# First attention: one product of probabilities and values, and one eviction, for the two tiles of a sequence

## The chip, the cores and the metric

The kernel runs on one core of one Trainium2 chip. Its engines work side by side and wait for each other by semaphores: TensorE (PE: matrix products; its weight loads are listed as PEld), VectorE (DVE), ScalarE (ACT), GpSimd (POOL) and SyncE (SP: DMA queue). Products land in PSUM, eight banks of 512 float32 columns on 128 partitions. The metric is the time of one execution on the device in microseconds (us), and lower is better. Before the change it was 1980.27 us, the median of three runs (1976.81 to 1982.54).

## The reference

The program is two transformer layers: an attention and a quantised feed-forward layer, then grouped attention and a linear layer, each with a residual and a layer norm. The change touches only the first attention (8 sequences of 256 tokens, 32 heads, latent keys and values of width 64):

```python
q = (rmsnorm(x @ q_a_w) @ q_b_w)               # 32 heads of 128 + 64
scores = (q_nope @ k_nope + rope(q_pe) @ rope(k_pe)) * 192 ** -0.5
scores = where(topk_mask & causal, scores, -inf)
attn = softmax(scores)
out = einsum('bhqk,bhkd->bqhd', attn, v)       # probabilities times values
x = layernorm(x + out.reshape(b, s, H * VD) @ o_w)
```

## The kernel before

The 2048 tokens are 16 tiles of 128 (`NT`), two tiles to a sequence. The heads are taken in 8 chunks of 4 (`NC`, `HC`). One chunk on one tile is a step `i`, 128 steps in all (`N`), and `t = i % 16`. `j = i % 2` is the place of the tile in its sequence: the first tile (`j` 0) sees one block of 128 keys, the second (`j` 1) two. The up-projection of the values and the output matrix are folded per chunk into one matrix (`Woh`, `Wol`, its high and low part), so probabilities are multiplied with the 64-wide latent itself (`latk`).

Every engine runs one loop over turns, written out by hand. There is no scheduler: an engine does its steps in the order of the source. Turn `i` on TensorE holds `scores(i)`, now and then a fold of the next chunk's weights (`tensor_fold_q` in turns 3 and 5 of 16, `tensor_fold_o` in 9 and 11), `p_transpose(i-2)` (L411), `q_transpose(i+1)` (L383), `q_project(i+2)` (L373 to L377), `o_project(i-3)` (L436 to L438) and `attend(i-2)` (L423). I call a turn even or odd by its `i`. An even turn has the cheap scores (L399, one key block), an odd turn the dear ones (L395 to L397, two key blocks).

`attend` multiplies latents with transposed probabilities `pT`. Its weights are 128x64: heads 0 and 1 go to PSUM partitions 0 to 63, heads 2 and 3 to 64 to 127, into the left half of bank 7 (`OB`). Then ScalarE copies that half to `oTh` (L878), VectorE takes the rest `oTl` (L1256), and one turn later `o_project` multiplies both with the folded output matrix into bank 0 (`MISC`). VectorE adds that bank to `X` (L1267; in the last chunk L1117, followed by the statistics of the layer norm, L1127 to L1129, with GpSimd's L1556, and the normalising L1271). Bank 7 is used twice in a turn: the second key block of `p_transpose` is written there too (`PTB + 1`), so `p_transpose` waits in its middle for the semaphore `oT`, and so does `attend` of a first tile.

On VectorE a turn is `mask_and_max(i)` (L1246), folds (L1082), `divide` (L1252; GpSimd multiplies, L1582), `normalise`, `q_transposed(i+1)` (qT L1234 or qTl L1231), `rotate(i+2)` (L1223, L1224), `o_project` (L1267) and `attended(i-2)` (L1256). In turns 0 to 8 it also does the last sequence's top-k search (L1105, L1107). On ScalarE a turn is folds (L785), `p_transposed(i-2)` (pT L874), `q_transposed` (qTh L860, odd steps only), `q_latent(i+2)` (L853), `exps(i)` (L867) and `attended(i-2)` (L878). After the last turn every engine passes `attention_done`, where it waits for all steps, before the feed-forward layer begins.

Of the kernel before, what the change touches and what calls it, by code (L numbers as in the profile page):

```python
# [17 lines left out]
P = 128  # L18
# [50 lines left out]
def build_in(nc, ctx, a, out):  # L69
# [3 lines left out]
    def sem(name):  # L73
        if name not in sems:
            sems[name] = ctx.enter_context(nc.semaphore(name))
        return sems[name]

    def sb(stack, name, shape, dt=F32):
        return stack.enter_context(nc.sbuf_tensor(name, shape, dt))
# [79 lines left out]
    nmax = [sb(work, f"nmax{i}", [P, HC]) for i in range(3)]  # L159
    psum_ = [sb(work, f"psum{i}", [P, HC]) for i in range(3)]  # L160
    rsum = [sb(work, f"rsum{i}", [P, HC]) for i in range(3)]
    oTh = [sb(work, f"oTh{i}", [P, 2, P], F32R) for i in range(2)]
    oTl = [sb(work, f"oTl{i}", [P, 2, P], F32R) for i in range(2)]
    work.close()
    attn.close()

# [88 lines left out]
    def attention_done(eng):  # L255
        eng.wait_ge(sem("oproj"), N)
        eng.wait_ge(sem("attn_normed"), NT)
        eng.wait_ge(sem("pT"), N)
        eng.wait_ge(sem("oT"), N)
        eng.wait_ge(sem("prob"), N)  # L260

    def ffn_done(eng):
# [99 lines left out]
    def tensor_attention():  # L362
# [39 lines left out]
        def p_transpose(i):  # L402
            j = i % 2
            pe.wait_ge(sem("prob"), i + 1)
            if i >= 1:
                pe.wait_ge(sem("pT"), i)
            for blk in range(j + 1):
                if blk == 1:
                    pe.wait_ge(sem("oT"), i)
                for s, h in enumerate(ORDER):  # L410
                    m = pe.transpose(PS[:, PTB + blk, s * P:(s + 1) * P],  # L411
                                     prob[i % 3][:, h, blk * P:(blk + 1) * P], ident[:])
            m.then_inc(sem("ptrans"), 1)

        def attend(i):
            t = i % NT
            b, j = divmod(t, 2)
            pe.wait_ge(sem("pT"), i + 1)
            if i >= 1 and not j:
                pe.wait_ge(sem("oT"), i)  # L420
            for blk in range(j + 1):
                for odd in range(2):
                    m = pe.matmul(PS[KVR * odd:KVR * (odd + 1), OB, 0:2 * P], latk[:, 2 * b + blk, 0:KVR],  # L423
                                  pT[i % 2][:, blk, 2 * P * odd:2 * P * (odd + 1)], start=(blk == 0), stop=(blk == j))
            m.then_inc(sem("pv"), 1)

        def o_project(i, misc_free):
            c, t = divmod(i, NT)
            w = c % 2
            pe.wait_ge(sem("oT"), i + 1)  # L430
            if t == 0:
                pe.wait_ge(sem("fold_o"), 2 * c + 2)
            if misc_free:
                pe.wait_ge(*misc_free)
            for q in range(2):
                pe.matmul(PS[:, MISC, :], oTh[i % 2][:, q, :], Woh[w][:, q, :], start=(q == 0), stop=False)  # L436
                pe.matmul(PS[:, MISC, :], oTh[i % 2][:, q, :], Wol[w][:, q, :], start=False, stop=False)  # L437
                m = pe.matmul(PS[:, MISC, :], oTl[i % 2][:, q, :], Woh[w][:, q, :], start=False, stop=(q == 1))  # L438
            m.then_inc(sem("oproj"), 1)

        misc_free = (sem("fold_o"), 2)
        for i in range(2):
            q_project(i)
        q_transpose(0)
        for i in range(N + 4):
            c, t = divmod(i, NT)
            if i < N:
                scores(i)
            if c + 1 < NC:
                if t in (3, 5):  # L450
                    tensor_fold_q(c + 1, t // 4, misc_free)
                    misc_free = (sem("fold_q"), 2 * (c + 1) + t // 4 + 1)
                if t in (9, 11):
                    tensor_fold_o(c + 1, t // 10, misc_free)
                    misc_free = (sem("fold_o"), 2 * (c + 1) + t // 10 + 1)
            if 2 <= i < N + 2:
                p_transpose(i - 2)
            if i + 1 < N:
                q_transpose(i + 1)
            if i + 2 < N:  # L460
                q_project(i + 2)
            if 3 <= i < N + 3:
                o_project(i - 3, misc_free if i < 4 or t in (3, 5, 9, 11) else None)
                if i - 3 < (NC - 1) * NT:
                    misc_free = (sem("acc"), i - 2)
                else:
                    misc_free = (sem("attn_added"), (i - 3) % NT + 1)
            if 2 <= i < N + 2:
                attend(i - 2)
        attention_done(pe)  # L470

# [377 lines left out]
    def scalar_attention():  # L849

        def q_latent(i):
            act.wait_ge(sem("r2"), i + 1)
            act.activation(qtok[i % 2][:, :, 0:KVR], PS[:, QB + i % 2, 0:256].rearrange("p (h n) -> p h n", h=HC),  # L853
                           ACT.Copy).then_inc(sem("q_abs"), 1)

        def q_transposed(i):
            if i % 2 == 0:
                return
            act.wait_ge(sem("qtrans"), i + 1)
            act.activation(qTh[:], PS[:, QTB, :].rearrange("p (h n) -> p h n", h=HC), ACT.Copy).then_inc(sem("qTh"), 1)  # L860

        def exps(i):
            nk = P * (i % 2 + 1)
            act.wait_ge(sem("masked"), i + 1)
            for h in range(HC):
                p = prob[i % 3][:, h, 0:nk]
                ins = act.activation(p, p, ACT.Exp, bias=nmax[i % 3][:, h:h + 1], scale=-1.0,  # L867
                                     accum_out=psum_[i % 3][:, h:h + 1])
            ins.then_inc(sem("exp"), 1)

        def p_transposed(i):
            j = i % 2
            act.wait_ge(sem("ptrans"), i + 1)
            act.activation(pT[i % 2][:, 0:j + 1, :], PS[:, PTB:PTB + j + 1, :], ACT.Copy).then_inc(sem("pT"), 1)  # L874

        def attended(i):
            act.wait_ge(sem("pv"), i + 1)
            act.activation(oTh[i % 2][:], PS[:, OB, 0:2 * P].rearrange("p (a n) -> p a n", a=2),  # L878
                           ACT.Copy).then_inc(sem("oTh"), 1)

        for i in range(2):
            q_latent(i)
        for i in range(N + 4):
            c, t = divmod(i, NT)
            if c + 1 < NC:
                if t in (3, 5):
                    scalar_fold_q(c + 1, t // 4)
                if t == 7:
                    scalar_fold_pe(c + 1)
                if t in (9, 11):  # L890
                    scalar_fold_o(c + 1, t // 10)
            if 2 <= i < N + 2:
                p_transposed(i - 2)
            if i + 1 < N:
                q_transposed(i + 1)
            if i + 2 < N:
                q_latent(i + 2)
            if i < N:
                exps(i)
            if 2 <= i < N + 2:  # L900
                attended(i - 2)
        attention_done(act)

    def scalar_ffn():
# [310 lines left out]
    def vector_attention():  # L1215
# [37 lines left out]

        def attended(i):
            dve.wait_ge(sem("oTh"), i + 1)
            dve.tensor_tensor(oTl[i % 2][:], PS[:, OB, 0:2 * P].rearrange("p (a n) -> p a n", a=2),  # L1256
                              oTh[i % 2][:].bitcast(F32), ALU.subtract).then_inc(sem("oT"), 1)

        def o_project(i):
            c, t = divmod(i, NT)  # L1260
# [14 lines left out]
            rotate(i)  # L1275
        q_transposed(0)
        topk_left = list(range(TOPK_STEPS))
        for i in range(N + 4):
            c, t = divmod(i, NT)
            if i < N:  # L1280
                mask_and_max(i)
                for n in topk_left[2 * i:2 * i + 2]:
                    vector_topk(B - 1, n)
            if c + 1 < NC:
                if t in (3, 5):
                    vector_fold_q(c + 1, t // 4)
                if t == 7:
                    vector_fold_pe(c + 1)
                if t in (9, 11):
                    vector_fold_o(c + 1, t // 10)  # L1290
            if 1 <= i <= N:
                divide(i - 1)
            done = i - 4 - (NC - 1) * NT
            if 0 <= done < NT:
                normalise(done)
            if i + 1 < N:
                q_transposed(i + 1)
            if i + 2 < N:
                rotate(i + 2)
            if 3 <= i < N + 3:  # L1300
                o_project(i - 3)
            if 2 <= i < N + 2:
                attended(i - 2)
        attention_done(dve)

    order = [u for m in range(FM) for u in (m, FM + m, 2 * FM + m)]
# [265 lines left out]
    def gpsimd_attention():  # L1572
# [10 lines left out]

        for i in range(2):
            rotate(i)
        for i in range(N + 4):
            if 1 <= i <= N:
                divide(i - 1)
            if i + 2 < N:
                rotate(i + 2)  # L1590
            if (NC - 1) * NT + 3 <= i < N + 3:
                gpsimd_rstd(i - 3 - (NC - 1) * NT)
        attention_done(pool)

    def gpsimd_ffn():
# [291 lines left out]
```

## Time and profile before

| | us |
|---|---|
| median of 3 runs | 1980.27 |
| the profiled execution's own time | 1971.37 |
| its span, first to last instruction | 1970.1 |
| PE busy in the span | 1816.1 |
| DVE busy | 1331.8 |
| ACT busy | 932.4 |
| POOL busy | 484.2 |
| mean granted TensorE clock | 0.970 |

The profile was taken in one execution. The busy times are averages over four stages of very different kinds. The attention loop that is changed lies between about 288 and 1083 us of the span. Starts and lengths in the rows further below are in microseconds, and lengths in lists of groups are in nanoseconds where the row says so. The ends of products on PE are modelled, so the distance from one start to the next, or from one end to the next, says more than a length.

### The profile page before, as it was taken

How to read it: one execution, taken by the hardware profiler on the slowest of the kernel's cores; microseconds unless marked ns; L12 is line 12 of the kernel's file. 1: busy time of each engine (PE TensorE's matmuls, PEld its weight loads, DVE VectorE, ACT ScalarE, POOL GpSimd, SP SyncE). 2: the span in 40 equal slices, each digit the busy share in tenths (PEclk: the TensorE clock that was granted, in tenths of full speed). 3: DMA queues.
4: the chain of work that ended last, by engine and by line, in shares of the span. 5: the costliest groups of instructions: out<-in, count | busy, mean ns of one | idle time of the engine just before them, and what ended most of it. 6: DMA issues, size and time to landing. Idle time of an engine off the chain costs nothing.

```text
span 1970.1 us, 28505 instructions
## 1 busy us (share of the span) xinstructions
PE 1816.1 (92%) x9920; PEld 1326.8 (67%) x9920; DVE 1331.8 (68%) x3813; ACT 932.4 (47%) x2448; POOL 484.2 (25%) x435
## 2 busy tenths in 40 slices
PE   7989878999999999999998789899968999999986
PEld 6878766777778777777776556777745555555442
DVE  2887877666666666666688897787855565656652
ACT  2323224556666555655554664455423444344441
POOL 0000002333333333333344331020220122212222
PEclk9999989999999999999999999899978999999998
DMA  5000012101010101010000340000013221122200
GB/s 181 24 22 12 11 53 77 44 1 43 1 44 1 43 1 44 1 62 1 1 1 1 105 134 1 1 1 1 0 43 89 54 55 30 45 60 55 61 13 16
DMA packets 47572, 70.66 MB, mean 36 GB/s; under 512 B 7682, under 2 KB 28195, under 8 KB 47429
## 3 DMA queue, kind: packets, MB, share of 16 engines
q1 hardware_dynamic: 47428, 68.84, 12.0%
q8 instruction: 80, 1.31, 0.3%
q14 instruction: 64, 0.52, 0.1%
HBM read 45.19 MB, written 4.23 MB: 25 GB/s over the span
## 4 chain that ended last, share of the span: by engine, by line
PE 63%; DVE 13%; issue 3%; ACT 3%; POOL 1%; DMA 1%; SPq 1%; DVEq 0%; POOLq 0%; ACTq 0%
PE PS L423 5%; PE PS L411 4%; PE PS L399 3%; PE PS L690 3%; PE PS L711 3%; PE PS L720 3%; PE PS L437 3%; PE PS L436 3%; PE PS L438 3%; PE PS L383 3%; PE PS L679 3%; PE PS L615 3%; PE PS L658 3%; PE PS L501 2%; PE PS L395 2%
## 5 line engine op out<-in xcount | busy, mean ns | idle before, releaser
L1582 POOL TENSOR_TENSOR prob<-prob,rsum 128x512 f32<-128x512 f32 (+1 forms) x128 | 190.5, 1489 | 422.5 <-DVE rsum L1252 422.5
L867 ACT ACTIVATE prob<-prob,nmax 128x128 f32<-128x128 f32 (+1 forms) x512 | 225.2, 444 | 0.0
L1474 DVE TENSOR_REDUCE gmax<-PS 128x2 f32<-128x512 f32 x256 | 164.4, 684 | 73.0 <-PE PS L658 73.0
L1033 ACT ACTIVATE gp<-PS 128x512 f32<-128x512 f32 x256 | 138.7, 595 | 120.6 <-PE PS L679 120.4
L1556 POOL TENSOR_TENSOR rstd<-stat,minus_half 128x1 f32<-128x1 f32 x64 | 36.2, 565 | 648.7 <-DVE stat L1129 648.7
L501 PE MATMUL PS<-x1h,ints 128*128 128x512 f32 x352 | 152.3, 433 | 28.3 <-DVE x1l L1315 11.3
L1246 DVE CUSTOM_DVE_ANT_0 prob<-PS,mask 128x128 f32<-128x128 f32 (+1 forms) x512 | 151.8, 353 | 5.7 <-PE PS L399 1.8
L1256 DVE TENSOR_TENSOR oTl<-PS,oTh 128x256 fp32r<-128x256 f32 x128 | 54.4, 425 | 141.7 <-ACT oTh L878 141.7
L874 ACT ACTIVATE pT<-PS 128x512 f32<-128x512 f32 (+1 forms) x128 | 104.0, 813 | 91.1 <-PE PS L411 91.1
L853 ACT ACTIVATE qtok<-PS 128x256 f32<-128x256 f32 x128 | 49.3, 385 | 203.0 <-DVE r L1224 203.0
L502 PE MATMUL PS<-x1l,ints 128*128 128x512 f32 x352 | 143.4, 407 | 0.0
L501 PEld LDWEIGHTS PS<-x1h,ints 128*128 128x128 f32 x352 | 68.5, 195 | 75.5 <-DVE half L1340 16.6
L287 PE MATMUL PS<-XT,wq_i 128*128 128x128 f32 x1024 | 119.0, 276 | 0.0
L287 PEld LDWEIGHTS PS<-XT,wq_i 128*128 128x128 f32 x1024 | 117.4, 192 | 1.7
L1267 DVE TENSOR_TENSOR X<-X,PS 128x512 f32<-128x512 f32 x112 | 77.0, 688 | 61.2 <-PE PS L438 61.2
L423 PE MATMUL PS<-pT,latk 128*64 128x256 f32 x768 | 111.2, 396 | 0.2 <-ACT pT L874 0.2
L679 PE MATMUL PS<-qs,ks 128*128 128x512 f32 x256 | 104.3, 488 | 6.7 <-DMA qs<-mlo 6.7
L411 PE MATMUL PS<-ident,prob 128*128 128x128 f32 x768 | 106.9, 274 | 3.6 <-DVE oTl L1256 3.6
L1576 POOL TENSOR_TENSOR qtok<-r 128x256 f32<-128x256 f32 x128 | 93.8, 733 | 63.0 <-DVE r L1224 63.0
L436 PE MATMUL PS<-Woh,oTh 128*128 128x512 f32 x256 | 101.9, 398 | 5.3 <-DVE Wl L1082 2.8
L1562 POOL TENSOR_SCALAR X<-X,mv,rstd 128x512 f32<-128x512 f32 x48 | 100.4, 2093 | 5.0
L437 PE MATMUL PS<-Wol,oTh 128*128 128x512 f32 x256 | 101.2, 395 | 0.0
(195 smaller groups left out, 4488.0 us busy)
## 6 DMA issues: line engine op xcount, KB each, us to landing
wt_o<-in_o_w SPq DMA_DIRECT2D x8, 1024.0 KB, 8.0
qs<-qhi SPq DMA_DIRECT2D x64, 128.0 KB, 2.3
packed<-in_qpack SPq DMA_DIRECT2D x33, 128.0 KB, 2.1
packed<-zeros SPq DMA_DIRECT2D x33, 128.0 KB, 3.0
XT<-in_xT SPq DMA_DIRECT2D x8, 512.0 KB, 3.8
wq_i<-in_wq_i SPq DMA_DIRECT2D x4, 1024.0 KB, 11.1
wt_qn<-in_qnT SPq DMA_DIRECT2D x8, 512.0 KB, 3.6
X<-in_x SPq DMA_DIRECT2D x4, 1024.0 KB, 8.8
```

Source lines behind the costliest of these rows:

```text
L287: m = pe.matmul(PS[:, 1 + n % 2, h * P:(h + 1) * P], wq_i[:, k, (4 * g + h) * ID:(4 * g + h + 1) * ID], XT[b % 2][:, k, P:S], start=(k == ...
L411: m = pe.transpose(PS[:, PTB + blk, s * P:(s + 1) * P], prob[i % 3][:, h, blk * P:(blk + 1) * P], ident[:])
L423: m = pe.matmul(PS[KVR * odd:KVR * (odd + 1), OB, 0:2 * P], latk[:, 2 * b + blk, 0:KVR], pT[i % 2][:, blk, 2 * P * odd:2 * P * (odd + 1)], ...
L436: pe.matmul(PS[:, MISC, :], oTh[i % 2][:, q, :], Woh[w][:, q, :], start=(q == 0), stop=False)
L437: pe.matmul(PS[:, MISC, :], oTh[i % 2][:, q, :], Wol[w][:, q, :], start=False, stop=False)
L501: pe.matmul(PS[:, YB + k, :], ints[:, kind, m, k, :], x1h[:, k, :], start=True, stop=False)
L502: pe.matmul(PS[:, YB + k, :], ints[:, kind, m, k, :], x1l[:, k, :], start=False, stop=True).then_inc(sem("y"), 1)
L679: pe.matmul(PS[:, GT + blk, :], ks[b % 2][:, h // 2, h % 2, blk * P:(blk + 1) * P], qs[b % 2][:, h // 2, :, j * P:(j + 1) * P], start=True ...
L867: ins = act.activation(p, p, ACT.Exp, bias=nmax[i % 3][:, h:h + 1], scale=-1.0, accum_out=psum_[i % 3][:, h:h + 1])
L1246: ins = dve.tensor_tensor_reduce(prob[i % 3][:, h, 0:nk], bank[:, h, 0:nk], mask, -QSCALE, 3.0e38, ALU.add, ALU.min, nmax[i % 3][:, h:h + 1])
L1474: dve.tensor_reduce(gmax[t % 2][:, :, p2, g], PS[:, GS + a_, :].rearrange("p (h n) -> p h n", h=2), AX.X, ALU.max, negate=True).then_inc(s ...
L1582: pool.tensor_tensor(p, p, rsum[i % 3][:].unsqueeze(2).broadcast_to([P, HC, nk]), ALU.mult).then_inc(sem("prob"), 1)
```

## The change

`attend` of both tiles of a sequence now stands in the odd turn. The first tile's result goes to the left half of bank 7 and the second tile's to the right half. One ScalarE copy and one VectorE subtraction of 512 columns take both, and `oTh` and `oTl` are twice as large. `o_project` comes one turn later (`i-4`), and its wait for the bank `MISC` is now always written out. The folds move from odd turns (3, 5, 7, 9, 11) to even ones (4, 6, 8, 10, 12), and the loops have one turn more. The semaphores `pv`, `oTh` and `oT` count sequences now, half as many. The middle wait of `p_transpose` asks for the pair before.

```diff
@@ tensor_attention
             for blk in range(j + 1):
-                if blk == 1:
-                    pe.wait_ge(sem("oT"), i)
+                if blk == 1 and i >= 2:
+                    pe.wait_ge(sem("oT"), i // 2)
...
         def attend(i):
-            pe.wait_ge(sem("pT"), i + 1)
-            if i >= 1 and not j:
-                pe.wait_ge(sem("oT"), i)
+            if not j:
+                pe.wait_ge(sem("pT"), i + 2)
             for blk in range(j + 1):
                 for odd in range(2):
-                    m = pe.matmul(PS[KVR * odd:KVR * (odd + 1), OB, 0:2 * P], latk[:, 2 * b + blk, 0:KVR],
+                    m = pe.matmul(PS[KVR * odd:KVR * (odd + 1), OB, 2 * P * j:2 * P * (j + 1)], latk[:, 2 * b + blk, 0:KVR],
                                   pT[i % 2][:, blk, 2 * P * odd:2 * P * (odd + 1)], start=(blk == 0), stop=(blk == j))
-            m.then_inc(sem("pv"), 1)
+            if j:
+                m.then_inc(sem("pv"), 1)
...
-            pe.wait_ge(sem("oT"), i + 1)
+            pe.wait_ge(sem("oT"), i // 2 + 1)
...
-        for i in range(N + 4):
+        for i in range(N + 5):
...
-                if t in (3, 5):
-                    tensor_fold_q(c + 1, t // 4, misc_free)
+                if t in (4, 6):
+                    tensor_fold_q(c + 1, t // 6, misc_free)
...
-            if 3 <= i < N + 3:
-                o_project(i - 3, misc_free if i < 4 or t in (3, 5, 9, 11) else None)
+            if 4 <= i < N + 4:
+                o_project(i - 4, misc_free)
...
-            if 2 <= i < N + 2:
+            if 2 <= i < N + 2 and i % 2:
+                attend(i - 3)
                 attend(i - 2)
@@ scalar_attention
-            act.activation(oTh[i % 2][:], PS[:, OB, 0:2 * P].rearrange("p (a n) -> p a n", a=2),
-                           ACT.Copy).then_inc(sem("oTh"), 1)
+            act.activation(oTh[i % 2][:].rearrange("p j a n -> p (j a n)"), PS[:, OB, :], ACT.Copy).then_inc(sem("oTh"), 1)
...
-            if 2 <= i < N + 2:
-                attended(i - 2)
+            if 2 <= i < N + 2 and i % 2:
+                attended(i // 2 - 1)
@@ vector_attention
-            dve.tensor_tensor(oTl[i % 2][:], PS[:, OB, 0:2 * P].rearrange("p (a n) -> p a n", a=2),
-                              oTh[i % 2][:].bitcast(F32), ALU.subtract).then_inc(sem("oT"), 1)
+            hi, lo = (o[i % 2][:].rearrange("p j a n -> p (j a n)") for o in (oTh, oTl))
+            dve.tensor_tensor(lo, PS[:, OB, :], hi.bitcast(F32), ALU.subtract).then_inc(sem("oT"), 1)
...
-            if 3 <= i < N + 3:
-                o_project(i - 3)
-            if 2 <= i < N + 2:
-                attended(i - 2)
+            if 4 <= i < N + 4:
+                o_project(i - 4)
+            if 2 <= i < N + 2 and i % 2:
+                attended(i // 2 - 1)
```

ScalarE's and VectorE's folds move with TensorE's, and GpSimd's `gpsimd_rstd` comes one turn later.

On TensorE, this is the end of an even turn and the start of the odd one behind it, before: output projection, `attend` of a first tile (64 columns of weights), scores of a second tile.

```order
L436 MATMUL PS<-Woh,oTh 128x512
L437 MATMUL PS<-Wol,oTh 128x512
L438 MATMUL PS<-Woh,oTl 128x512
L423 MATMUL PS<-pT,latk 64x256 x2
L395 MATMUL PS<-kTh,qTh 128x256
L396 MATMUL PS<-kTl,qTh 128x256
L397 MATMUL PS<-kTh,qTl 128x256
```

The same place now (o_project's lines are one further down):

```order
L437 MATMUL PS<-Woh,oTh 128x512
L438 MATMUL PS<-Wol,oTh 128x512
L439 MATMUL PS<-Woh,oTl 128x512
L395 MATMUL PS<-kTh,qTh 128x256
L396 MATMUL PS<-kTl,qTh 128x256
L397 MATMUL PS<-kTh,qTl 128x256
```

The two products of 64-column weights are gone from between them. Here is the end of an odd turn on TensorE, before:

```order
L437 MATMUL PS<-Wol,oTh 128x512
L438 MATMUL PS<-Woh,oTl 128x512
L423 MATMUL PS<-pT,latk 64x256 x4
L399 MATMUL PS<-kT,qT 128x128 x4
L411 MATMUL PS<-ident,prob 128x128 x4
```

And now:

```order
L438 MATMUL PS<-Wol,oTh 128x512
L439 MATMUL PS<-Woh,oTl 128x512
L422 MATMUL PS<-pT,latk 64x256 x6
L399 MATMUL PS<-kT,qT 128x128 x4
L411 MATMUL PS<-ident,prob 128x128 x4
```

The two products stand with the other four, in one run of six. On VectorE, this is the end of an even turn before, where the remainder `oTl` stands between the adding to X and the next mask:

```order
L1223 TENSOR_TENSOR r<-PS,rc 128x256
L1224 TENSOR_TENSOR r<-PS,rs 128x256
L1267 TENSOR_TENSOR X<-X,PS 128x512
L1256 TENSOR_TENSOR oTl<-PS,oTh 128x256
L1246 ISA prob,nmax<-PS,mask 128x256
```

And now:

```order
L1235 COPY qT<-PS 128x512
L1224 TENSOR_TENSOR r<-PS,rc 128x256
L1225 TENSOR_TENSOR r<-PS,rs 128x256
L1268 TENSOR_TENSOR X<-X,PS 128x512
L1258 TENSOR_TENSOR oTl<-PS,oTh 128x512
L1247 ISA prob,nmax<-PS,mask 128x128
```

This second piece is the end of an odd turn, the only one that still has `oTl`, now of 512 columns. In an even turn X is followed by the mask at once.

## Rows read from the trace of the kernel before

**Rows 1.** One stretch of the loop: us, busy us of each engine, PEclk, DMA share, GB/s

```profile
360.00:1059.00 699.00, 699.00 (x4444) 544.82 (x4443) 462.10 (x1702) 417.71 (x1375) 260.61 (x242) 1.00 0.06 20
```

**Rows 2.** Waits from 361 to 1058: waiter, released by, us in total, times, longest

```profile
PEld PS L423 <- issue: 42.2, 116, 0.4
PEld PS L395 <- issue: 22.3, 58, 0.4
PEld PS L399 <- issue: 21.9, 57, 0.4
...
PEld PS L411 <- issue: 10.6, 13, 0.8
```

**Rows 3.** Chain that ended last, end to end: start, us, piece

```profile
1051.51 0.23 PE PS L438
1051.73 0.58 PE PS L423 x4
1052.32 0.32 PE PS L395
1052.63 0.11 PE PS L396
...
1057.80 1.01 PE PS L423 x8
```

**Rows 4.** The same chain: starts of the scores of first tiles

```profile
360.21 1.09 PE PS L399 x8
...
384.61 1.09 PE PS L399 x8
396.21 1.09 PE PS L399 x8
...
1058.82 1.09 PE PS L399 x8
```

**Rows 5.** The same chain: a transposition behind full weights, and one behind 64-column weights

```profile
366.95 1.01 PE PS L358 x4
367.96 1.03 PE PS L411 x8
...
1053.93 0.87 PE PS L411 x8
```

**Rows 6.** Order of time, one turn: start, us, engine, line, operands, idle before

```profile
806.75 1.08 PE L423 MATMUL PS<-pT,latk 128*64 128x256 f32 x8
...
808.50 0.36 ACT L878 ACTIVATE oTh<-PS 128x256 fp32r<-128x256 f32 x1
...
810.52 0.69 DVE L1231 TENSOR_TENSOR qTl<-PS,qTh 128x512 fp32r<-128x512 f32 x1 [0.27 <-ACT qTh L860]
...
812.88 0.39 PE L395 MATMUL PS<-kTh,qTh 128*128 128x256 f32 x1
```

**Rows 7.** Groups of 306 to 1083: evictions of 512 columns, busy us, mean ns

```profile
L785 ACT ACTIVATE Woh<-PS 128x512 fp32r<-128x512 f32 x14 | 8.4, 600 | 19.8 <-PE PS L358 19.8
L1082 DVE TENSOR_TENSOR Wol<-PS,Woh 128x512 fp32r<-128x512 f32 x14 | 9.7, 692 | 2.4 <-ACT Woh L785 2.4
```

**Rows 8.** Chain that ended last, turns 2 and 3

```profile
303.73 1.17 PE PS L399 x8
...
309.49 1.54 ACT prob L867 x8
311.03 0.28 ACT oTh L878
...
311.67 0.41 DVE prob L1246
```

**Rows 9.** Order of time, end of the loop

```profile
1069.25 2.11 DVE L1271 TENSOR_SCALAR X<-X,mv,rstd 128x512 f32<-128x512 f32 x1 [0.15 <-POOL rstd L1556]
...
1073.54 0.66 PE L411 MATMUL PS<-ident,prob 128*128 128x128 f32 x4 [1.64 <-DVE oTl L1256]
...
1082.18 0.55 DVE L1271 TENSOR_SCALAR X<-X,mv,rstd 128x512 f32<-128x512 f32 x1 [0.67 <-POOL rstd L1556]
```

More of the change, by code:

```diff
@@ L161, in build_in @@
     rsum = [sb(work, f"rsum{i}", [P, HC]) for i in range(3)]
-    oTh = [sb(work, f"oTh{i}", [P, 2, P], F32R) for i in range(2)]
-    oTl = [sb(work, f"oTl{i}", [P, 2, P], F32R) for i in range(2)]
+    oTh = [sb(work, f"oTh{i}", [P, 2, 2, P], F32R) for i in range(2)]
+    oTl = [sb(work, f"oTl{i}", [P, 2, 2, P], F32R) for i in range(2)]
     work.close()
@@ L258, in attention_done @@
         eng.wait_ge(sem("pT"), N)
-        eng.wait_ge(sem("oT"), N)
+        eng.wait_ge(sem("oT"), N // 2)
         eng.wait_ge(sem("prob"), N)
@@ L435, in o_project @@
             for q in range(2):
-                pe.matmul(PS[:, MISC, :], oTh[i % 2][:, q, :], Woh[w][:, q, :], start=(q == 0), stop=False)
-                pe.matmul(PS[:, MISC, :], oTh[i % 2][:, q, :], Wol[w][:, q, :], start=False, stop=False)
-                m = pe.matmul(PS[:, MISC, :], oTl[i % 2][:, q, :], Woh[w][:, q, :], start=False, stop=(q == 1))
+                hi, lo = (o[i // 2 % 2][:, i % 2, q, :] for o in (oTh, oTl))
+                pe.matmul(PS[:, MISC, :], hi, Woh[w][:, q, :], start=(q == 0), stop=False)
+                pe.matmul(PS[:, MISC, :], hi, Wol[w][:, q, :], start=False, stop=False)
+                m = pe.matmul(PS[:, MISC, :], lo, Woh[w][:, q, :], start=False, stop=(q == 1))
             m.then_inc(sem("oproj"), 1)
@@ L449, in tensor_attention @@
             if c + 1 < NC:
-                if t in (3, 5):
-                    tensor_fold_q(c + 1, t // 4, misc_free)
[L452 to L455, printed above, removed]
+                if t in (4, 6):
+                    tensor_fold_q(c + 1, t // 6, misc_free)
+                    misc_free = (sem("fold_q"), 2 * (c + 1) + t // 6 + 1)
+                if t in (10, 12):
+                    tensor_fold_o(c + 1, t // 12, misc_free)
+                    misc_free = (sem("fold_o"), 2 * (c + 1) + t // 12 + 1)
             if 2 <= i < N + 2:
@@ L461, in tensor_attention @@
                 q_project(i + 2)
-            if 3 <= i < N + 3:
-                o_project(i - 3, misc_free if i < 4 or t in (3, 5, 9, 11) else None)
-                if i - 3 < (NC - 1) * NT:
-                    misc_free = (sem("acc"), i - 2)
-                else:
-                    misc_free = (sem("attn_added"), (i - 3) % NT + 1)
-            if 2 <= i < N + 2:
+            if 4 <= i < N + 4:
+                o_project(i - 4, misc_free)
+                if i - 4 < (NC - 1) * NT:
+                    misc_free = (sem("acc"), i - 3)
+                else:
+                    misc_free = (sem("attn_added"), (i - 4) % NT + 1)
+            if 2 <= i < N + 2 and i % 2:
+                attend(i - 3)
                 attend(i - 2)
@@ L877, in attended @@
             act.wait_ge(sem("pv"), i + 1)
-            act.activation(oTh[i % 2][:], PS[:, OB, 0:2 * P].rearrange("p (a n) -> p a n", a=2),
-                           ACT.Copy).then_inc(sem("oTh"), 1)
+            act.activation(oTh[i % 2][:].rearrange("p j a n -> p (j a n)"), PS[:, OB, :], ACT.Copy).then_inc(sem("oTh"), 1)
         for i in range(2):
             q_latent(i)
-        for i in range(N + 4):
+        for i in range(N + 5):
             c, t = divmod(i, NT)
             if c + 1 < NC:
-                if t in (3, 5):
-                    scalar_fold_q(c + 1, t // 4)
-                if t == 7:
+                if t in (4, 6):
+                    scalar_fold_q(c + 1, t // 6)
+                if t == 8:
                     scalar_fold_pe(c + 1)
-                if t in (9, 11):
-                    scalar_fold_o(c + 1, t // 10)
+                if t in (10, 12):
+                    scalar_fold_o(c + 1, t // 12)
             if 2 <= i < N + 2:
@@ L1277, in vector_attention @@
         topk_left = list(range(TOPK_STEPS))
-        for i in range(N + 4):
+        for i in range(N + 5):
             c, t = divmod(i, NT)
@@ L1284, in vector_attention @@
             if c + 1 < NC:
-                if t in (3, 5):
-                    vector_fold_q(c + 1, t // 4)
-                if t == 7:
+                if t in (4, 6):
+                    vector_fold_q(c + 1, t // 6)
+                if t == 8:
                     vector_fold_pe(c + 1)
-                if t in (9, 11):
-                    vector_fold_o(c + 1, t // 10)
+                if t in (10, 12):
+                    vector_fold_o(c + 1, t // 12)
             if 1 <= i <= N:
                 divide(i - 1)
-            done = i - 4 - (NC - 1) * NT
+            done = i - 5 - (NC - 1) * NT
             if 0 <= done < NT:
@@ L1585, in gpsimd_attention @@
             rotate(i)
-        for i in range(N + 4):
+        for i in range(N + 5):
             if 1 <= i <= N:
@@ L1590, in gpsimd_attention @@
                 rotate(i + 2)
-            if (NC - 1) * NT + 3 <= i < N + 3:
-                gpsimd_rstd(i - 3 - (NC - 1) * NT)
+            if (NC - 1) * NT + 4 <= i < N + 4:
+                gpsimd_rstd(i - 4 - (NC - 1) * NT)
         attention_done(pool)
```

## The prediction

> **What bounds the kernel now.** I read the busy time by stretch first, to see whether the changed loop has one limiting engine. From turn 10 to turn 126 it does: PE is busy for 699.00 of 699.00 us at a granted clock of 1.00, the upper level (2.4 GHz), while DVE has 462.10 and ACT 417.71 [rows 1]. So whatever DVE and ACT wait for each other costs nothing there, and halving the evictions is worth nothing by itself either. Only what shortens TensorE's own sequence counts.
>
> Next I read the waits. PE's products waited for nobody in this stretch, but its weight loads have pauses released by "issue", no other engine: 116 before attend (L423), 58 before the dear scores (L395), 57 before the cheap ones (L399), each under 0.4 us, and 13 before L411 [rows 2]. Every attend has one in front and one behind. The 13 before L411 are the 13 places of the stretch where the fold L358 stands in front of it, which also has weights of 64 columns. Output projection and q projection wait for semaphores as well and have no such pause. So the pause belongs to the change between 128x64 and 128x128 weights, not to a wait.
>
> Third, the chain of waits end to end gives the price. A regular pair of turns takes 396.21 - 384.61 = 11.60 us [rows 4]. The stretch from the scores of turn 10 to those of turn 126 is 58 pairs and 1058.82 - 360.21 = 698.61 us [rows 4]. 58 x 11.60 = 672.8, and the other 25.8 us are 13 output folds and 12 q folds: there is no stall left in it.
>
> **The change part by part.**
>
> The price of one visit to 64 columns. Eight instructions of attend take 1.01 us and four take 0.58 [rows 3], so four cost 0.43, and 0.15 comes on top once per visit. The first L395 behind it takes 0.32 where its equals take 0.12 (L396 0.11) [rows 3]: 0.20 more. Together 0.35 us. A second witness: L411 x8 takes 1.03 behind the fold of 64 columns and 0.87 behind full weights [rows 5], 0.16 on the way out. From both sides: if only the excess inside attend went, a removed visit would be worth 0.15. If the idle time of the weight loads were a true loss, it would be worth 42.2/116 + 22.3/58 = 0.36 + 0.38 = 0.75 [rows 2]. I take 0.35, because starts and ends add up to the 11.60 without rest, whereas the loads' idle time partly lies beside products of 512 columns still streaming.
>
> The Trainium skill (TensorEngine Tiling (Array Packing), section Tiling Modes) says that changing the tiling mode drains TensorE, while changing the tile within a mode does not. The pauses of 0.36 to 0.38 us at every change of weight width [rows 2] agree. The page gives no figure, so by it the visits halve and the sum keeps the price of the rows. The skill (Perfetto Trace Analysis, section Per-engine timelines) also says that a matmul's reported end is an estimate from its size. That is a reason to doubt the 0.15 and 0.20 singly, though not their sum, which the pair's 11.60 holds.
>
> Even turns lose their visit, and odd turns get 12 instructions where they had 8: 12 x 0.107 + 0.15 = 1.44 us. No product disappears. Per pair PE then needs 11.60 - 0.35 = 11.25 us. Over 58 pairs: 58 x 0.35 = 20.3 us. **Term 1: -20.3** (bounds 8.7 and 43.5).
>
> What covers the new order. The tightest new distance is from the late, wide eviction to qTl, which the scores of the next odd turn need. I count from the start A of attend in an odd turn. Before: oTh at A + 1.75 (ACT had exps until then), qTl at A + 3.77 to 4.46, scores at A + 6.13 [rows 6]. After: ACT is held by the same exps, so oTh again starts at A + 1.75 (attend ends near 1.5). It takes 0.60 instead of 0.36 [rows 6, 7], and oTl 0.69 [rows 7] instead of roughly 0.42 for half the columns (my estimate from the same ratio as the copy's): about 0.5 us later in all. If the mask, the reciprocal and qTl behind it move by the whole 0.5, qTl ends at A + 4.95 (the four instructions more on PE delay qTh by 0.43, beside it, not on top). PE reaches the scores later by the 0.43 of the longer run and sooner by the 0.58 that the four had cost before those scores: 6.13 + 0.43 - 0.58 = A + 5.98. That leaves 1.0 us. Queued behind the wider oTl are the mask, the q part and the adding to X; none is waited for earlier than that. The output projection of the pair needs oTl 1.4 us later at the earliest (it stands behind scores, two transpositions and q projection). The added wait for MISC asks for an adding to X from the turn before, about 4 us earlier. The folds in even turns need ACT and DVE for 1.3 us between scores and output projection, which the same 2.5 us of work before it cover. Double width of oTh and oTl costs memory only. All these: 0, and each would cost its lateness times 58 if the cover were gone.
>
> Turns 2 to 9. Here PE is not the limit. The chain runs DVE, exps, oTh, oTl, next mask: in turn 2 exps take 1.54 us from 309.49, the copy 0.28, and the next mask starts at 311.67 [rows 8]. In even turns this link is cut: the mask of turn 3 needs the scores alone, which are ready about 1.6 us earlier. In odd turns the chain stays and is 0.6 longer (0.60 + 0.69 [rows 7] against 0.36 + 0.42). Followed turn by turn, the scores of turn 10 come 3.7 us earlier, 1.2 of it only because an output fold (1.01 + 0.16 [rows 5]) now falls behind that point. **Term 2: -2.5** (bounds 0 and -8). The upper one is all waiting of PE: from 303.73 to 360.21 are 56.5 us for 4 x 11.60 + 1.2 + 2 x 0.88 = 49.3 of work [rows 4, 5, 8], 0.88 being what a q fold has left of the 25.8.
>
> The end. After turn 126 the loop ran on for 1082.73 - 1058.82 = 23.9 us, on VectorE and waits. Now the last two tiles are evicted together, and their two output projections (6 products of 0.23 each [rows 3]) stand behind it, one bank between them, so the second waits for the first's adding to X. Added are a projection of 1.4, an adding of 0.7, and 0.6 of wider evictions. Removed are the 1.64 us in which the last p_transpose waited for oTl [rows 9] (it now asks for the pair before), which is counted at about half, since layer-norm work with a normalising of 2.11 [rows 9] holds VectorE there anyway. 1.4 + 0.7 + 0.6 - 0.8 = 1.9, so the loop ends 25.8 us after that point. **Term 3: +1.9** (bounds 0 and +4).
>
> Sum: -20.3 - 2.5 + 1.9 = -20.9 us. The profiled execution took 1971.37, so it would take 1950.5. That one was 8.9 below the median of the runs shown, so against the median 1980.27 the forecast is 1959.4 us. Nothing behind the loop changes: the feed-forward layer starts after attention_done and shifts whole.
>
> **The rivals.**
>
> A, the pauses stay: they belong to each tile's attend call (the wait for pT, or a new region of the bank), not to the visit. For it: each pause does stand in front of an instruction that has a wait. Against it: L411 has one only behind the fold, and projections with waits have none. Then term 1 is nothing and -2.5 + 1.9 stay: about 1979.7. The change would not do what it seems to. Chance 0.08.
>
> B, slower: the combined eviction is late. Its place is oTl of 512 columns in the odd turn, and its price is the two engines' sharing seen once, where a normalising took 2.11 instead of 0.55 beside GpSimd's divide [rows 9], 1.56 more. oTl would end at A + 4.6, and the scores would be 1.56 - 1.0 = 0.56 late. That is more than the 0.35 won, so 0.21 x 58 = 12.2 us lost, which with the other terms gives 1980.3 + 12.2 - 0.6 = 1992. It turns slower from a lateness of 1.35 on. Against it: oTl reads PSUM, and POOL's divide is not running at A + 2.4. Chance 0.04.
>
> C, the idle time counts in full: 58 x 0.75 = 43.5, which gives 1980.3 - 43.5 - 0.6 = 1936. For it are the 86 us of pauses in rows 2, against it that ends add up without them. Chance 0.06.
>
> **How the numbers follow.** The forecast has 0.82: its own range takes 0.28 to 0.42 for a visit (16 to 24 us), 0 to -8 for the start, 0 to +4 for the end, and about 3 us by which medians of this kernel differ: 1949 to 1969. About 0.3%, or 6 us, is what a measurement can tell from no change. I widen a little towards A and towards other stretches (clock dips behind the loop): 1947 to 1971. Faster by over 0.3% are the forecast but for its upper edge, and C: 0.88. Within 0.3%: A and that edge, 0.08. Slower: 0.04.
>
> **What would show it.** A regular pair of turns at 11.25 us instead of 11.60, and PE busy throughout. about 58 instead of 116 issue pauses before attend, none before L395, and 57 before L399 as now. Attend in runs of 12 instructions, 1.44 us. DVE's wait for oTh less than halved, without effect on PE. qTl done about 1 us ahead of the scores. Scores of turn 10 at about 356.5, the end of the loop 26 us after those of turn 126. Wrong would be: pairs at 11.6 (A), pairs with a stall of PE before L395 released by qTl (B), or pairs at 10.85 (C).

## The result and the profile after

| | before | after |
|---|---|---|
| median, first measurement | 1978.54 us (4 runs, 1970.95 to 1982.54) | 1960.89 us (4 runs, 1960.04 to 1961.35) |
| ratio after to before | | 0.992, 95% interval 0.9897 to 0.9942 |
| the same kernel a second time | 1976.45 us (13 runs, 1969.82 to 1981.58) | 1956.89 us (4 runs), ratio 0.9902 (0.9875 to 0.9928) |
| span of the profiled execution | 1970.1 us | 1960.0 us |

The change makes the kernel about 18 us faster, between 0.6 and 1.3%. The forecast was 1959.4 us against 1980.27. One execution of an experiment further below (the changed kernel at full width) took 2809.42 us at a mean granted clock of 0.591 and is left out there.

The stretch that [rows 1] showed is still TensorE's alone. This is the busy time by stretch of the changed kernel (us, busy us of PE, PEld, DVE, ACT, POOL, granted clock):

```profile
360.00:1030.00 670.00, 670.00 (x4385) 546.92 (x4384) 442.31 (x1618) 408.52 (x1294) 255.38 (x236) 1.00 0.07 21
```

PE is busy for 670.00 of 670.00 us. What changed is what it does in them. The waits of 361 to 1030 us, to be read against [rows 2]:

```profile
DVE oTl L1258 <- ACT oTh L880: 85.7, 57, 1.6
...
PEld PS L399 <- issue: 21.9, 57, 0.4
PEld PS L422 <- issue: 21.0, 57, 0.4
...
PEld PS L411 <- issue: 11.4, 14, 0.8
```

The product (now L422) has 57 pauses instead of 116, and L395 has left the list. L399 keeps its 57. DVE's wait for oTh fell from 129.2 us (111 times, 361 to 1058 us) to 85.7, and PE, busy throughout, gained nothing by that. The chain of waits end to end shows one pair of turns, in answer to [rows 3, 4]:

```profile
393.71 1.45 PE PS L422 x12
395.16 1.09 PE PS L399 x8
...
399.44 0.23 PE PS L439
399.68 0.11 PE PS L395
...
404.97 1.22 PE PS L422 x9
```

Twelve instructions take 1.45 us (1.44 was worked out), the first L395 behind the output projection takes 0.11 where it took 0.32, and the pair takes 404.97 - 393.71 = 11.26 us instead of 11.60. (The last row is cut by the window. Starts in order of time differ from those in the chain by up to 0.07 us.)

**The start of the loop** is where the forecast missed. TensorE's waits from 299 to 361 us and the chain there:

```profile
PE PS L437 <- DVE Wl L1083: 5.1, 2, 3.3
PE PS L395 <- DVE qTl L1232: 3.1, 2, 1.7
```

```profile
303.82 1.17 PE PS L399 x8
...
310.28 0.42 DVE prob L1247
...
318.50 0.20 DVE prob L1247
...
321.19 0.34 DVE Wl L1083
321.53 0.14 issue
321.66 0.47 PE PS L437
...
323.31 0.21 PE PS L395
...
325.91 0.42 DVE prob L1247
...
359.05 1.09 PE PS L399 x8
```

The mask of turn 3 comes at 310.28 instead of 311.67 [rows 8], as said. But in turn 4 (its mask starts at 318.50) the output projection (L437) waits for VectorE's part of the q fold, which stands behind two top-k steps, and the dear scores stand behind the projection. Each L395 then takes 0.21 us where 0.12 is usual. The busy time by stretch, with the granted clock third from the end, shows where the slower products stand:

```profile
318.00:320.00 2.00, 0.35 (x2) 0.00 (x0) 1.97 (x12) 1.02 (x3) 0.00 (x0) 1.00 0.00 0
320.00:322.00 2.00, 0.34 (x2) 0.32 (x3) 1.93 (x7) 0.00 (x0) 0.32 (x1) 1.00 0.00 0
322.00:324.00 2.00, 2.00 (x11) 1.78 (x10) 1.49 (x4) 1.12 (x6) 2.00 (x2) 0.79 0.04 8
324.00:326.00 2.00, 2.00 (x11) 2.00 (x11) 0.12 (x2) 0.79 (x5) 0.27 (x1) 0.50 0.00 0
326.00:328.00 2.00, 2.00 (x15) 1.92 (x14) 1.97 (x11) 0.81 (x1) 0.00 (x0) 0.86 0.00 0
```

TensorE stood nearly still from 318 to 322 us, and the clock then fell to its lower level (0.50 of 2.4 GHz) while it worked again. When the changed kernel ran a second time (first experiment below), turn 4 kept the upper level and the clock fell in the same place of turn 6, where the output projection waits for the second q fold:

```profile
333.00:335.00 2.00, 0.11 (x1) 0.14 (x2) 1.93 (x8) 0.00 (x0) 0.09 (x1) 1.00 0.00 0
335.00:337.00 2.00, 2.00 (x8) 1.62 (x9) 1.18 (x4) 0.90 (x4) 2.00 (x2) 0.75 0.00 0
337.00:339.00 2.00, 2.00 (x12) 2.00 (x10) 0.58 (x1) 1.02 (x6) 0.50 (x1) 0.50 0.00 0
```

The scores of turn 10 start 55.23 us after those of turn 2, against 56.48 before [rows 4, 8]. In a second profile of each it is 55.54 against 56.46.

**The end of the loop**, in order of time:

```profile
1038.43 1.16 PE L399 MATMUL PS<-kT,qT 128*128 128x128 f32 x8
...
1051.56 1.10 PE L411 MATMUL PS<-ident,prob 128*128 128x128 f32 x8 [0.61 <-POOL prob L1583]
...
1056.92 0.50 PE L437 MATMUL PS<-Woh,oTh 128*128 128x512 f32 x1 [1.42 <-DVE oTl L1258]
```

The last p_transpose no longer waits for oTl, as [rows 9] had it for 1.64 us. It waits 0.61 us for GpSimd instead. The next stage's first transfer is issued at 1064.8 us, 26.4 us after the scores of turn 126 (1038.43). Before it was issued at 1082.8, 24.0 us after them. In the second profiles it is 26.3 and 25.2 us, so the end became 1.1 to 2.4 us longer.

### The profile page after: what moved, and what is told of

Read it like the earlier page. It is cut to its first block, busy times and chain, and to the rows that moved or that the text cites. A ratio compares the mean times of both kernels' runs of the same rounds, so it can differ in the third digit from the quotient of the medians.

```text
span 1960.0 us, 28410 instructions
## 1 busy us (share of the span) xinstructions
PE 1807.4 (92%) x9920; PEld 1348.2 (69%) x9920; DVE 1318.8 (67%) x3749; ACT 928.7 (47%) x2384; POOL 484.6 (25%) x435
## 4 chain that ended last, share of the span: by engine, by line
PE 63%; DVE 14%; issue 3%; ACT 3%; POOL 1%; DMA 1%; SPq 0%; DVEq 0%; POOLq 0%; ACTq 0%
PE PS L422 4%; PE PS L411 4%; PE PS L692 3%; PE PS L399 3%; PE PS L713 3%; PE PS L617 3%; PE PS L722 3%; PE PS L437 3%; PE PS L681 3%; PE PS L439 3%; PE PS L438 3%; PE PS L660 3%; PE PS L383 2%; PE PS L503 2%; PE PS L504 2%
## 5 line engine op out<-in xcount | busy, mean ns | idle before, releaser
L437 PE MATMUL PS<-Woh,oTh 128*128 128x512 f32 x256 | 101.9, 398 | 8.2 <-DVE Wl L1083 5.1
L1258 DVE TENSOR_TENSOR oTl<-PS,oTh 128x512 fp32r<-128x512 f32 x64 | 44.3, 692 | 95.9 <-ACT oTh L880 95.9
L411 PE MATMUL PS<-ident,prob 128*128 128x128 f32 x768 | 106.1, 274 | 0.6 <-POOL prob L1583 0.6
L439 PE MATMUL PS<-Woh,oTl 128*128 128x512 f32 x256 | 101.4, 396 | 0.0
```

The costliest lines, as they stand in the source:

```text
L411: m = pe.transpose(PS[:, PTB + blk, s * P:(s + 1) * P], prob[i % 3][:, h, blk * P:(blk + 1) * P], ident[:])
L437: pe.matmul(PS[:, MISC, :], hi, Woh[w][:, q, :], start=(q == 0), stop=False)
L439: m = pe.matmul(PS[:, MISC, :], lo, Woh[w][:, q, :], start=False, stop=(q == 1))
```

## The experiments

From the first table: the loop ends 18.0 us earlier, but the spans differ by 10.1 us. The first two runs ask about that, and the others about the price of a visit and the start.

**The changed kernel again.** No edit.

> The changed kernel unaltered, timed and profiled again. Both traces so far show the attention loop ending 18.0 us earlier (1082.7 to 1064.7 us) while the spans differ by only 10.1 us (1970.1 to 1960.0). Theory 1: the other 8 us are not the change's but variation of the granted TensorE clock in the last 100 us (0.86 after against 0.97 before in one stretch of 50 us), so the loop again ends at 1064.7 +- 0.5, the time is 1961 +- 2, 18 us under the median of before, and the last stretch may come out at another clock. Theory 2: the shifted start costs later stages 8 us for good. Then the time is again 18 us under before's median only by chance, and before comes out nearer 1971 in these rounds: a difference of 10 us.

Measured: 1956.89 us, ratio 0.9902 (0.9875 to 0.9928), and before stands at 1976.45. The loop ended at 1063.8 us (its first scores came 1.3 us earlier in this execution) and the rest took 892.0 us against 895.2. Theory 2 asked for before near 1971, which did not come.

**The kernel before again.** No edit.

> The kernel before unaltered, profiled a second time. The first profile of it took 887.3 us from the end of the attention loop to the end of the span, the changed kernel 895.2 and 892.0 in its two profiles, the variants with the same code behind the loop 889.7 to 896.3. Theory 1 (this part varies from execution to execution with the granted clock, and the first profile was at its fast end): the loop again ends at 1082.8 +- 2, and what follows takes 889 to 897 us, so the time is 1973 to 1981. Theory 2 (the changed kernel really costs about 6 us there): 887 +- 1 again, and a time of 1971.

Measured: 1977.1 us. The loop ended at 1082.8 us again, and the rest took 1975.8 - 1082.8 = 893.0 us. Its 50 us before the last 50, then the same of the changed kernel's first profile:

```profile
1876.00:1926.00 50.00, 43.10 (x174) 20.04 (x172) 23.73 (x62) 20.63 (x38) 13.02 (x10) 0.86 0.03 12
```

```profile
1860.00:1910.00 50.00, 43.06 (x172) 19.99 (x171) 23.75 (x62) 20.63 (x38) 13.02 (x10) 0.86 0.03 12
```

They are alike, and both have the clock at 0.86, where the first profile of before had 0.97. Up to the last product of L615 (1837.9 and 1837.5 us) the two executions of before are level, and all of the 5.7 us between 887.3 and 893.0 arises behind them, where the clock differs. Theory 2 is excluded. Theory 1 fits: what follows the loop takes 887 to 896 us over all the profiles, whatever stands in the loop, and the shortest had the highest clock in these 50 us. That the clock there makes the whole difference is not shown: other profiles with 0.86 took from 889.7 to 896.3 us. Below I therefore compare the loop by itself, from its first scores to the stage's end: 788.9 and 790.1 us before, 770.8 and 771.1 after.

**Two visits instead of one.** Same instructions, same evictions, same depth:

```diff
+            if 2 <= i < N + 2 and i % 2:
+                attend(i - 3)
             if 4 <= i < N + 4:
                 o_project(i - 4, misc_free)
...
             if 2 <= i < N + 2 and i % 2:
-                attend(i - 3)
                 attend(i - 2)
```

> The changed kernel with the first tile's product moved ahead of the output projection of the same odd turn, the second tile's left behind it. Same instructions, same combined evictions, same pipeline depth, but two visits to 64-column weights per pair of turns instead of one. Theory (a visit costs 0.35 us, whatever is in it): pairs of turns at 11.60 instead of 11.26 us, 116 issue pauses before the product instead of 57, the loop 20 to 21 us longer than in the changed kernel, about 1981. Rival 1 (the pauses belong to each tile's call or its wait): nothing changes, since the number of calls is the same, 1961. Rival 2 (the gain came from half as many evictions and semaphores on ScalarE and VectorE): nothing changes, 1961.

Measured: 1980.55 us, ratio to before 1.0026 (1.0009 to 1.0044), the loop 794.5 us long. Waits of the steady stretch (365 to 1030 us), and one visit in the chain:

```profile
PEld PS L422 <- issue: 40.1, 110, 0.4
PEld PS L437 <- issue: 21.2, 55, 0.4
PEld PS L399 <- issue: 21.2, 55, 0.4
```

```profile
391.34 0.58 PE PS L422 x4
391.93 0.43 PE PS L437
```

The whole gain is gone (+23.5 us of loop), with the combined evictions still in place. Of this, 20.2 us lie between the scores of turn 10 and those of turn 126, the price of 58 visits. The pauses are back, and the 0.20 us on the way out now falls on the output projection (0.43 instead of 0.23). A regular pair takes 11.61 us. Rivals 1 and 2 are excluded: the number of calls and of evictions was that of the changed kernel. It is even a little slower than before the change, because of the loop's end: 29.1 us from the scores of turn 126, where the changed kernel takes 26.4 and the one before 24.0. What lengthens this end was not traced.

**No visit at all, on the changed kernel and on the one before.**

```diff
-                for odd in range(2):
-                    m = pe.matmul(PS[KVR * odd:KVR * (odd + 1), OB, ...], latk[:, 2 * b + blk, 0:KVR],
-                                  pT[i % 2][:, blk, 2 * P * odd:2 * P * (odd + 1)], ...)
+                m = pe.matmul(PS[:, OB, ...], latk[:, 2 * b + blk, :],
+                              pT[i % 2][:, blk, 0:2 * P], ...)
```

> The changed kernel with the product of probabilities and values done with 128-column weights (latent and rotary half together) for the first two heads of a chunk, the other two heads left out. Half as many instructions of twice the length: L399 shows 0.11 us for 128 columns, so 256 columns at full width cost about 0.22 each, and two of them as much as four before. So the time in the product is the same 0.43 us per key block, but there is no change of weight width in it. Theory: the last 0.35 us per pair goes too, pairs at 10.91 instead of 11.26 us, no issue pauses before the product or before L399, 58 x 0.35 = 20 us under the changed kernel, about 1941. Rival 1 (pauses belong to the wait for pT or a new PSUM region): pairs stay at 11.26 and the time at 1961. A third outcome is that another engine takes over: in the last chunk VectorE's chain already has the same length as TensorE's, so there up to 2.4 us less may be won.

> The kernel before with the same full-width product (first two heads of a chunk only, the other two left out), nothing else changed. Theory: both visits of a pair go, pairs at 11.60 - 0.70 = 10.90 us, the same as in the changed kernel at full width, so the time is 1978 - 41 = about 1938 and the change itself would then be worth nothing. Rival 1 (pauses belong to waits): pairs at 11.60, 1978. If pairs come out between 10.9 and 11.3, a wait has taken over: the middle wait of p_transpose for oT, or qTl before the scores.

Both versions leave out two of the four heads of each chunk. Measured: 1940.51 us (3 runs, ratio to before 0.9817, 0.9787 to 0.9847) and 1945.86 us (0.9839, 0.9806 to 0.9872). The changed kernel at full width, chain of waits:

```profile
385.82 1.29 PE PS L421 x6
387.11 0.89 PE PS L399 x8
...
396.74 1.29 PE PS L421 x6
```

Six instructions of 128x128 weights take 12 x 0.1075 = 1.29 us and no more: the 0.15 inside the product is gone. L399 x8 takes 0.89 instead of 1.09: the 0.20 behind it is gone. The pair takes 10.92 us (10.91 expected), and the loop is 752.8 us long, 18.2 less. Both parts of a visit's price are thus seen to go.

The kernel before came to 11.09 us in pairs without a fold, not 10.90. In order of time it shows a new wait in the middle of p_transpose:

```profile
386.80 0.42 DVE L1255 TENSOR_TENSOR oTl<-PS,oTh 128x256 fp32r<-128x256 f32 x1 [1.04 <-ACT oTh L877]
387.28 0.42 PEld L411 LDWEIGHTS PS<-ident,prob 128*128 128x128 f32 x4 [0.19 <-DVE oTl L1255]
```

So once TensorE is 0.7 us quicker, the old order meets its wait for oTl, which the visits had covered. The changed order has that wait against the pair before and is free of it. My statement that the change would then be worth nothing was wrong by 0.17 us a pair. The loops (756.3 and 752.8 us) differ by only 3.5 us, because the changed order's end is 2.5 us longer here too and a fold more falls into its steady stretch.

**Two evictions for the combined result.**

```diff
-            act.activation(oTh[i % 2][:]..., PS[:, OB, :], ACT.Copy).then_inc(sem("oTh"), 1)
+            for k in range(2):
+                act.activation(oTh[i % 2][:, k]..., PS[:, OB, 2 * P * k:2 * P * (k + 1)], ACT.Copy).then_inc(sem("oTh"), 1)
```

and the same on VectorE.

> The changed kernel with the combined result taken by two copies of 256 columns on ScalarE and two subtractions of 256 on VectorE, as before the change, instead of one of 512 each. Theory (one visit on TensorE is the gain, fewer evictions are not): oTh 2 x 0.28 = 0.56 instead of 0.49 and oTl 2 x 0.34 instead of 0.69 end to end, so pairs stay at 11.26 us and the time within 1 us of the changed kernel, 1961. Rival (the single eviction carries part of the gain): pairs longer by some of the 0.1 us, at most 58 x 0.1 = 6 us, 1967.

Measured: 1958.26 us, ratio to before 0.9897 (0.987 to 0.9924). Regular pairs stay at 11.26 us. The loop is 772.0 us long, 1 us more, with nothing of it between the scores of turns 10 and 126. In turns 3, 5 and 7, where the evictions stand on the chain, mask to mask takes 8.34 us instead of 8.22, 0.4 in all. The end is 0.4 us longer. The "one eviction for both" in the change's description is worth 1 us at most, and the medians do not show it.

**The output folds into the same visit.**

```diff
         for i in range(N + 5):
+            if c + 1 < NC and t in (10, 12):
+                tensor_fold_o(c + 1, t // 12, misc_free)
+                misc_free = ...
             if i < N:
                 scores(i)
...
-                if t in (10, 12):
-                    tensor_fold_o(c + 1, t // 12, misc_free)
-                    misc_free = ...
```

> The changed kernel with the output folds (also 64-column weights) moved on TensorE from behind the scores of turns 10 and 12 to ahead of them, so that they stand right behind the product and share its visit. Theory: 14 visits less, 14 x 0.35 = 4.9 us, about 1956, and no issue pause before L411. Rival: the fold must wait for VectorE to empty the bank of the output projection (adding to X ends about 0.8 us after the product starts, the product lasts 1.45), and a late adding would give the gain back as a wait before L358: 1961.

Measured: 1954.02 us, ratio to before 0.9881 (0.9862 to 0.9899), the loop 767.8 us, 3.2 less than in the changed kernel where 4.9 was expected. The chain:

```profile
357.90 1.45 PE PS L422 x12
359.35 0.86 PE PS L358 x4
360.21 1.09 PE PS L399 x8
```

L358 takes 0.86 instead of 1.01 [rows 5] and never waits for the bank. What goes per fold is 0.15 inside it and 0.16 behind it, since it used to stand before transpositions, where the way out costs 0.16 and not 0.20 [rows 5]. That makes 14 x 0.31 = 4.3 us. The last 1.1 us lies in turn 4 again, at the wait for the q fold. In this execution the clock fell earlier (granted 0.60 from 319 to 321 us, 0.50 from 321 to 325), and the output projection's products ran at the lower level too:

```profile
320.71 0.77 PE PS L437
321.47 0.43 PE PS L438
321.90 0.43 PE PS L439
```

These six products take 2.9 us, where the changed kernel's took 1.65 from 321.66 on.

**The q folds in odd turns.**

```diff
-                if t in (4, 6):
-                    tensor_fold_q(c + 1, t // 6, misc_free)
+                if t in (5, 7):
+                    tensor_fold_q(c + 1, t // 7, misc_free)
```

with the same on ScalarE and VectorE, and the rotary part in turn 9.

> The changed kernel with the q folds in turns 5 and 7 of 16 instead of 4 and 6 (and the rotary part in 9 instead of 8). In the changed kernel the output projection of turn 4 waits 3.3 us, and that of turn 6 1.8 us, for VectorE's part of the fold behind a top-k step, and the dear scores stand behind it: the term I had at -2.5 us came to about 0. TensorE's clock also fell to the lower level for some 2 us behind this wait (granted 0.50 from 324 to 326 us). Theory: in odd turns this wait lies beside exps, the scores of turns 5 and 7 wait for qTl alone, the scores of turn 10 come 3 us (2 to 4) earlier, nothing changes in the steady stretch: about 1958. Rival: the chain over exps, oTh and oTl sets these turns whatever the fold does, and its own step merely moves: 1961.

Measured: 1954.58 us, ratio to before 0.9883 (0.9861 to 0.9905), the loop 767.3 us, 3.6 less than in the changed kernel. TensorE's waits from 299 to 356 us, and the scores of turns 2 and 10 in the chain:

```profile
PE PS L437 <- DVE Wl L1083: 1.0, 2, 0.5
```

```profile
302.91 1.17 PE PS L399 x8
...
317.61 0.20 DVE prob L1247
...
322.74 0.42 DVE prob L1247
...
354.75 1.09 PE PS L399 x8
```

51.84 us instead of 55.23: 3.4 earlier, where 3 was expected. The wait for the fold fell from 5.1 to 1.0 us, and the granted clock was 1.00 from 300 to 354 us. From the mask of turn 4 to that of turn 5 it is 322.74 - 317.61 = 5.13 us. Before the change it was 6.61 (319.73 to 326.34). In the changed kernel it was 7.41 (318.50 to 325.91) with the clock at its lower level, and 6.27 in its second profile (317.24 to 323.51), with the clock at 1.00. A fold in an even turn thus costs 1.1 us at the start, and the lower clock another 1.1 in one of the two turns (1.4 in the second profile). So the folds' new place in even turns had taken back what the new order had won there.

**Both together.**

> Both of the two edits before on the changed kernel: output folds right behind the product, q folds in odd turns. If both theories hold they add up: 4.9 + 3 = 8 us under the changed kernel, about 1953, 25 us or 1.3% under the kernel before. If the q folds' gain is not real it is 1956.

Measured: 1951.02 us (5 runs), ratio to before 0.9868 (0.9847 to 0.9888), the loop 763.0 us: 8 us less than in the changed kernel, as expected. Of the versions that leave nothing out it has the lowest median.

## Why the prediction was right

- **Bound.** Right: PE was busy in all 670 us of the steady stretch after the change too, so shortening its sequence by 0.35 us a pair shortened the pair by that.
- **Term 1, -20.3.** Right. From the scores of turn 10 to those of turn 126: 1038.43 - 358.98 = 679.45 us, both in order of time. An output fold more falls into it (1.17), so 678.3 against 698.6, 20.3 less. The price of 0.35 and its two parts were seen apart: at full width the 0.15 inside and the 0.20 behind are both gone.
- **The cover.** Right in size. In a pair of the changed kernel qTl ran from 397.84 for 0.69 us and the scores started at 399.52, 1.0 us later, as worked out. In the end of the last chunk, without q projections between, it was gone: L395 waited 0.31 us for qTl at 1042.44. I had not named that place.
- **Term 2, -2.5.** Wrong by its whole size. The stretch from turn 2 to turn 10 is 0.9 to 1.25 us shorter, and an output fold of 1.17 left it for the steady stretch, so about 0. The step that failed was "Followed turn by turn, the scores of turn 10 come 3.7 us earlier". The first link, the mask of turn 3, was right (1.4 against 1.6). Turns 4 and 6 had the same link to give (6.61 us before, 5.13 without the fold), and there they gave 0.3 us, or lost 0.8 to 1.1 where the clock fell, because the output projection waited for the fold's lower part: that cost 1.1 us in each of the two turns, and the lower clock behind the wait 1.1 more in one of them (1.4 in the second profile). By the mask of turn 5 only 0.4 us of the lead were left in the first profile (325.91 against 326.34). I had costed the moved folds at nothing for the steady stretch, where that holds, and not asked again at the start. Moving them to odd turns gave 3.4 us back, which is these three parts together.
- **Term 3, +1.9.** Right in sign, measured 26.4 - 24.0 = +2.4, and +1.1 in the second pair of profiles. Its parts were not measured one by one.
- **Sum.** -20.9 forecast. The loop became 18 to 19 us shorter (788.9 and 790.1 to 770.8 and 771.1), and the medians differ by 17.7 and 19.6. What is missing is term 2. The forecast of 1959.4 came within 1.5 us of the first median (1960.89) partly by luck: the gain was 3.2 us smaller than forecast there, and the median of before that I added it to was 1.7 us above that of all four runs.
- **Rivals.** A is excluded by the two visits and the full width. B did not happen. C is excluded: the idle time of the weight loads, 0.75 us per visit, fell by 42.2 + 22.3 - 21.0 = 43.5 us over the stretch, and the time by 20.3. The idle time overstated the loss about twofold. My reason, that it partly lies beside products still streaming, was argued and not measured.
- **Range.** My stated bounds add up to 1948 to 1968 us, not 1949 to 1969. The result lies inside either.
- **My two baselines.** I added the gain to the median, not to the profiled execution. That was right for a reason I did not know: the first profile of before was a quick execution in its last 130 us.

## What to carry to other kernels

Where TensorE is the bound, list the weight shapes in the order of its instructions. Each stay in a column-tiled shape (here 128x64) cost an entry and an exit of the same size wherever it was measured (0.35 us together), so put such products together, folds included, and read the price from ends in the chain of waits and not from the idle time of the weight loads. When steps are moved from one kind of turn to another, ask again in each phase of the loop who stands behind them, since a place that is free in the steady phase need not be free where another engine leads. And compare the changed stage by itself: later stages that do not change differed by 5.7 us between two profiles of one kernel.

## What the runs showed of the hardware

- A visit to 128x64 weights costs 0.35 us at a granted clock of 1.00: 0.15 in its run and 0.20 on the next product of full weights, or 0.16 before transpositions (L411 x8 1.03 instead of 0.87). Length and content of the visit made no difference in those seen: 4, 8 or 12 instructions, with or without the fold.
- Two float32 products of 64-column weights side by side take the same time as one of 128 columns: four instructions 0.43 us, two at full width 0.43 us.
- Four microseconds in which TensorE was busy for 0.69 us were followed by a granted clock of 0.79, 0.50 and 0.86 in the next three stretches of 2 us, all of full work, at a cost of about 1.1 us (12 products of 0.21 instead of 0.12). The place and the length of the fall differ between executions: turn 4 or turn 6, and once long enough to take six products of 512 columns with it (0.43 instead of 0.23 each). None is seen from turn 2 to turn 10 with the q folds in odd turns, nor in the two profiles of before.
